# Value rows of a cross-attention block: all of them in fp32r, by way of device memory

## The diff under test

- All 8 units of V' of a quad (2 halves of the keys x 4 groups of 4 heads) are row units in split fp32r, from ct_hi, ct_lo, n_hi and n_lo. The fp32 units and the tile n_w are gone.
- The columns of the context are ordered key outer, sequence inner, so that a row unit comes out in the order of a contiguous block of memory. K' is put back in the old order by ScalarE's evacuation, which reads PSUM with a stride of 4 elements.
- Each row unit is saved to a device memory tensor v_mem by one DMA of 256 KB (8 a quad), and the whole V' of a quad is read into vp by one DMA of 2 MB, after the attention of the quad before. The last quad is read in two parts.
- The fill of a period is 8 K' units and the 8 V' units of the next quad, in the order of FILL.
- VectorE sums the context after the softmax sums; GpSimd's subtraction of the maxima is split in two with the exponent of the second layer norm between them. The order at the end and some banks are changed to suit.

```diff
-        v_rows = [sb(f"v_rows{i}", [P, QB, D]) for i in range(QB)]
+        v_rows = [sb(f"v_rows{i}", [P, QB, D]) for i in range(2 * QB)]
...
-        V_UNITS, K_UNITS = QB, 8
+        V_UNITS = K_UNITS = 8
...
+        END_BANK = (3, 6, 7, 0, 1, 2, 3, 6)
...
+        FILL = "k0 k1 k2 k3 k4 k5 o0 o1 o2 o3 k6 o4 k7 o5 o6 o7"
+        FIRST_FILL = [("v", 0, u) for u in range(V_UNITS)]
+
+        def fills(n):
+
+            own = FIRST_FILL if n == 0 else []
+            if makes_k(n):
+                return own + [("kv"[c == "o"], n + (c == "o"), int(u)) for c, u in (w for w in FILL.split())]
+            return own + [("v", n + 1, u) for u in range(V_UNITS) if live(n + 1)]
+
+        def evacuated(n, i):
+
+            kind, m, u = fills(n)[i]
+            return (k_evac, H + K_UNITS * m + u + 1) if kind == "k" else (rows_evac, V_UNITS * m + u + 1)
...
-            def move_rows(n, h4):
+            def save_row(n, u):
+
+                jh, h4 = u // QB, u % QB
+                if n >= 2:
+                    sp.wait_ge(vp_loaded, 16 * (n - 1))
+                sp.wait_ge(rows_evac, V_UNITS * n + u + 1)
+                sp.dma_start(v_mem[n % 2, h4 * R:(h4 + 1) * R, :, jh, :], v_rows[u][:, :, :].rearrange("p a e -> p (a e)")).then_inc(rows_saved[u], 16)
+
+            def load_v(n):
 
                 if n and n < LAST:
                     sp.wait_ge(attn_ready, n)
-                sp.wait_ge(rows_evac, QB * n + h4 + 1)
-                for b in range(QB):
-                    sp.dma_start(vp[last(n)][h4 * R:(h4 + 1) * R, b, 0, :, :],
-                                 v_rows[h4][b * R:(b + 1) * R, :, :]).then_inc(vp_moved[h4], 16)
+                for u in range(V_UNITS):
+                    sp.wait_ge(rows_saved[u], 16 * (n + 1))
+                sp.dma_start(vp[last(n)].rearrange("p b c a e -> p (b c a e)"),
+                             v_mem[n % 2].rearrange("p b c x -> p (b c x)")).then_inc(vp_loaded, 16)
 
             for n in PERIODS:
                 g, r = n // 2, n % 2
                 if live(n, 2):
                     turn_hid(n - 2)
+                if n == 0:
+                    for u in range(V_UNITS):
+                        save_row(0, u)
                 if live(n):
-                    move_rows(n, 0)
-                    if r == 1 and g + 2 < GROUPS:
-                        load_ctx(g + 2)
-                    for h4 in range(1, QB):
-                        move_rows(n, h4)
-                if live(n) and r == 1 and g + 2 < GROUPS:
-                    load_xt(g + 2)
-                if live(n, 2):
-                    store(n - 2)
+                    load_v(n)
                 if makes_k(n) and r == 0:
                     if g:
                         sp.wait_ge(x1_done, 2 * g)
                     sp.dma_start(x_res[(g + 1) % 2][:], x[g + 1]).then_inc(xres_loaded[(g + 1) % 2], 16)
+                if r == 1 and g + 2 < GROUPS:
+                    load_xt(g + 2)
+                elif g + 2 < GROUPS:
+                    load_ctx(g + 2)
+                if live(n + 1):
+                    for u in range(4):
+                        save_row(n + 1, u)
+                if live(n, 2):
+                    store(n - 2)
+                if live(n + 1):
+                    for u in range(4, V_UNITS):
+                        save_row(n + 1, u)
             turn_hid(LAST - 3)
-            for n in (LAST - 1, LAST):
-                for h4 in range(QB):
-                    move_rows(n, h4)
+            load_v(LAST - 1)
+            for jh in range(2):
+                for u in range(QB * jh, QB * jh + QB):
+                    save_row(LAST, u)
+            for jh in range(2):
+                for u in range(QB * jh, QB * jh + QB):
+                    sp.wait_ge(rows_saved[u], 16 * (LAST + 1))
+                sp.dma_start(vp[1][:, :, jh, :, :].rearrange("p b a e -> p b (a e)"),
+                             v_mem[LAST % 2, :, :, jh, :]).then_inc(vp_end, 16)
             store(LAST - 3)
...
-            def v_tiles(n, b, dst):
-
-                col = (n % 2 * 4 + 2) * P // 2 + b * R
-                for h4 in range(QB):
-                    t = mm(dst[h4 * R:(h4 + 1) * R, :], ct[n // 2 % 2][:, col:col + R], heads_of(n_w, h4),
-                           start=True, stop=True)
-                t.then_inc(v_ready, 1)
-
-            def v_row_unit(n, h4, dst):
-
-                par, cols = n // 2 % 2, slice(n % 2 * 2 * P, n % 2 * 2 * P + P)
-                hi, lo = heads_of(n_hi, h4), heads_of(n_lo, h4)
+            def v_unit(n, u, dst):
+
+                par, col = n // 2 % 2, (2 * (n % 2) + u // QB) * P
+                cols = slice(col, col + P)
+                hi, lo = heads_of(n_hi, u % QB), heads_of(n_lo, u % QB)
                 mm(dst, ct_hi[par][:, cols], hi, start=True, stop=False)
                 mm(dst, ct_lo[par][:, cols], hi, start=False, stop=False)
                 mm(dst, ct_hi[par][:, cols], lo, start=False, stop=True).then_inc(rows_ready, 1)
...
-            def fill_v(n, b):
-                if b == 0:
-                    pe.wait_ge(ctx_loaded[n // 2 % 2], 16 * (n // 4 + 1))
-                if n == LAST:
-                    pe.wait_ge(*((v_evac, V_UNITS * n - 1), (v_evac, V_UNITS * n), (rows_evac, QB * n + 1),
-                                 (rows_evac, QB * n + 2))[b])
-                elif n == LAST - 1:
-                    if b == 0:
-                        pe.wait_ge(rows_evac, QB * n + 4)
-                    elif b == 1:
-                        pe.wait_ge(h_step, H_STEPS * (n - 2) + 4)
-                    elif b == 3:
-                        pe.wait_ge(biased, 3 * LAST + 2)
-                elif b == 0:
+            def fill(n, i):
+
+                i += len(FIRST_FILL) if n == 0 else 0
+                if i >= len(fills(n)):
+                    return
+                kind, m, u = fills(n)[i]
+                if i >= 4:
+                    pe.wait_ge(*evacuated(n, i - 4))
+                elif i < 2:
                     pe.wait_ge(biased, 3 * n + 2)
-                elif b == 2:
+                elif i == 2:
                     pe.wait_ge(biased, 3 * n + 3)
-                elif b == 3 and n:
-                    pe.wait_ge(rows_evac, QB * n + 4)
-                v_tiles(n, b, banks[v_bank(n, b)])
-
-            def fill_k(n, u):
-                if not makes_k(n):
-                    return
-                if u == 0 and n % 2 == 0:
-                    pe.wait_ge(ctlo_ready, n // 2 + 2)
-                if u < 4 and n == 0:
-                    pe.wait_ge(rows_evac, u + 1)
-                elif u < 4:
-                    pe.wait_ge(v_evac, V_UNITS * n + u + 1)
+                elif n:
+                    pe.wait_ge(*evacuated(n - 1, len(fills(n - 1)) - 1))
+                if kind == "k":
+                    if u == 0 and m % 2 == 0:
+                        pe.wait_ge(ctlo_ready, m // 2 + 2)
+                    k_unit(8 * (m % 2) + u, (m // 2 + 1) % 2, banks[i % 4])
                 else:
-                    pe.wait_ge(k_evac, H + K_UNITS * n + u - 3)
-                k_unit(8 * (n % 2) + u, (n // 2 + 1) % 2, banks[u % 4])
-
-            def fill_rows(n, h4):
-
-                if n == 0:
-                    pe.wait_ge(n_lo_done, h4 + 1)
-                    pe.wait_ge(v_evac, h4 + 1)
-                elif n < LAST:
-                    pe.wait_ge(k_evac, H + K_UNITS * (n - 1) + h4 + 5)
-                elif h4 < 2:
-                    pe.wait_ge(biased, 3 * n + 2 + h4)
+                    v_unit(m, u, banks[i % 4])
...
+            def fill_end(n, u):
+
+                if u >= 6:
+                    pe.wait_ge(rows_evac, V_UNITS * n + u - 5)
+                elif u >= 3:
+                    pe.wait_ge(biased, 3 * n + 2 + u // 5)
+                elif u:
+                    pe.wait_ge(h_step, H_STEPS * (n - 3) + 4)
                 else:
-                    pe.wait_ge(v_evac, V_UNITS * (n - 1) + h4 - 1)
-                v_row_unit(n, h4, banks[row_bank(n, h4)])
+                    pe.wait_ge(*evacuated(n - 2, len(fills(n - 2)) - 1))
...
-                    pe.wait_ge(rows_evac, QB * n + 2)
+                    pe.wait_ge(*evacuated(n - 1, len(fills(n - 1)) - 3))
...
+                if n == LAST:
+                    pe.wait_ge(vp_end, 32)
+                else:
+                    pe.wait_ge(vp_loaded, 16 * (n + 1))
...
-                fill_v(n, 0)
-                fill_v(n, 1)
-                fill_v(n, 2)
-                fill_v(n, 3)
                 if n == 0:
-                    for h4 in range(QB):
-                        fill_rows(0, h4)
-                fill_k(n, 0)
-                fill_k(n, 1)
-                fill_k(n, 2)
-                fill_k(n, 3)
+                    for i in range(-V_UNITS, 0):
+                        fill(0, i)
+                for i in range(0, 8):
+                    fill(n, i)
                 if n == 0:
                     sum_n()
                 if live(n, 1):
```

(196 more changed lines are left out.)

39 lines of the change are left out of this document (15 added, 24 removed).

## The computation

```
def attn(q, k, v, Wq, Wk, Wv, Wo, bo, mask):            # 16 heads of 64, DIM 128, B 128, N 64
    dots = einsum('bhid,bhjd->bhij', heads(q @ Wq), heads(k @ Wk)) * 64 ** -0.5
    dots = where(mask, -max, dots); dots = where(causal, -max, dots)
    out = einsum('bhij,bhjd->bhid', softmax(dots), heads(v @ Wv))
    return merge(out) @ Wo + bo
x = x + attn(layernorm(x), ctx, ctx, ...)               # x, ctx: (128, 64, 128) fp32
x = x + ffn(layernorm(x))                               # ternary weights, int8-like activations, inner 512
```

## Where the time went without the edit

| what | value |
|---|---|
| time, median of 3 | 697.3 us |
| profiled execution, its own time and its span | 696.44 us, 694.6 us |
| PE busy, mean granted clock | 670.0 us (96%), 0.99 |
| DVE / ACT / POOL busy | 538.7 / 488.2 / 350.1 us |
| share of PE in the chain that ended last | 91% |
| DMA queue q1 | 61.83 MB, 36.4% of the 16 engines' span |
| vp<-v_rows (two tiles of destination) | 512 DMAs, 64 KB each, 2.0 us to landing |

### Its profile

How to read it: one execution, slowest core, us unless ns; L and a number is a source line. 1 busy time by engine, 2 the same in 40 slices (tenths; PEclk the granted TensorE clock), 3 DMA queues, 4 the chain that set the end, 5 groups by cost and what they waited for, 6 DMA issues and landing times.

```text
span 694.6 us, 18984 instructions
## 1 busy us (share of the span) xinstructions
PE 670.0 (96%) x7235; PEld 450.7 (65%) x7266; DVE 538.7 (78%) x1398; ACT 488.2 (70%) x864; POOL 350.1 (50%) x357
## 2 busy tenths in 40 slices
PE   8999999999999999999999999999999999999963
PEld 5576766677666667666666767666676766667451
DVE  5667878777788777787877778787777887787976
ACT  5768767767866767876676787667678667768543
POOL 0536554554555555455455455546454554644541
PEclk9999999999999999999999999999999999999995
DMA  8023433333433434343333334343333433332421
GB/s 267 2 77 92 99 86 85 86 96 88 109 100 74 95 77 102 84 115 78 97 88 82 103 86 110 81 92 86 85 100 92 110 74 96 86 82 72 99 60 38
DMA packets 71834, 63.04 MB, mean 91 GB/s; under 512 B 43584, under 2 KB 47936, under 8 KB 71744
## 3 DMA queue, kind: packets, MB, share of 16 engines
q1 hardware_dynamic: 71744, 61.83, 36.4%
HBM read 15.91 MB, written 4.19 MB: 29 GB/s over the span
## 4 chain that ended last, share of the span: by engine, by line
PE 91%; DVE 3%; issue 2%; POOL 2%; DMA 1%; ACT 0%; POOLq 0%; SPq 0%; DVEq 0%
PE ps_up L460 8%; PE ps_up L344 7%; PE ps_a L485 7%; PE ps_b L571 6%; PE ps_up L333 5%; PE ps_up L334 4%; PE ps_up L335 4%; PE ps_kv L344 4%; PE ps_low L344 4%; PE ps_a L489 4%; PE ps_low L470 4%; PE ps_u L553 2%; PE ps_up L352 2%; PE ps_up L354 2%; PE ps_up L353 2%
## 5 line engine op out<-in xcount | busy, mean ns | idle before, releaser
L665 ACT ACTIVATE vp<-ps_up 128x512 f32<-128x512 f32 x61 | 36.4, 597 | 134.5 <-PE ps_up L344 134.5
L1192 POOL TENSOR_TENSOR prob_up<-prob_up,row_rec 128x512 f32<-128x512 f32 x62 | 63.8, 1051 | 125.3 <-DVE row_rec L975 125.3
L1178 POOL TENSOR_TENSOR hid_b<-hid,neg_round 128x512 bf16<-128x512 f32 x62 | 63.1, 1039 | 94.8 <-ACT hid L665 94.8
L1183 POOL TENSOR_TENSOR prob_up<-prob_up,row_max 128x1024 f32<-128x1024 f32 x31 | 59.3, 1913 | 61.0 <-DVE row_max L960 61.0
L1024 DVE SCALAR_TENSOR_TENSOR gated<-gated,ps_g 128x512 f32<-128x512 f32 x60 | 41.2, 687 | 54.3 <-ACT gated L749 53.3
L953 DVE SCALAR_TENSOR_TENSOR prob_up<-ps_up,rs,bias_up 128x512 f32<-128x512 f32 x62 | 43.7, 747 | 45.3 <-PE ps_up L460 45.3
L665 ACT ACTIVATE kp<-ps_up 128x512 f32<-128x512 f32 x124 | 71.0, 605 | 10.1 <-PE ps_up L335 7.5
L485 PEld LDWEIGHTS ps_a<-vp,prob_t 128*32 128x32 f32 x1984 | 55.3, 110 | 19.0 <-issue 17.9
L460 PE MATMUL ps_up<-kp,xt 128*32 128x256 f32 (+1 forms) x768 | 61.9, 454 | 0.0
L344 PE MATMUL ps_up<-n_w,ct 128*32 128x512 f32 x504 | 60.2, 593 | 0.9 <-DVE prob_up L953 0.9
L485 PE MATMUL ps_a<-vp,prob_t 128*32 128x128 f32 x1984 | 59.9, 273 | 0.8 <-ACT prob_t L665 0.8
(11 more groups left out here) (257 smaller groups left out, 1806.5 us busy)
## 6 DMA issues: line engine op xcount, KB each, us to landing
vp<-v_rows SPq DMA_DIRECT2D x496, 64.0 KB, 2.0
ct<-in_ctx_t SPq DMA_DIRECT2D x16, 256.0 KB, 2.9
x_res<-in_x SPq DMA_DIRECT2D x16, 256.0 KB, 2.8
xt<-in_x_t SPq DMA_DIRECT2D x16, 256.0 KB, 3.2
out<-x SPq DMA_DIRECT2D x32, 128.0 KB, 2.4
kp<-v_rows SPq DMA_DIRECT2D x16, 64.0 KB, 2.0
hid_t<-hid_b SPq DMA_TRANSPOSE x62, 2.9
kp<-in_wk SPq DMA_DIRECT2D x2, 256.0 KB, 4.0
```

Of the source, the lines that this page charges most:

```text
L665: copy = lambda dst, src, **kw: nc.scalar.activation(dst, src, ACT.Copy, **kw)
L1178: p.tensor_tensor(hid_b[:, c, :], hid[0][:, c, :], neg_round[:].broadcast_to([P, F]), ALU.add).then_inc(hb_ready, 1)
L1183: p.tensor_tensor(up, up, top[:, 0, :].rearrange("p (c h o) -> p c h o", c=1, o=1) .broadcast_to([P, 2, H, R]), ALU.subtract).then_inc(shi ...
L1192: p.tensor_tensor(up[:, half, :, :], up[:, half, :, :], rows(rec[:, 0, :], H, R), ALU.mult).then_inc(normed, 1)
```

## Forecast, written ahead of the run

TensorE was taken to bound the periods. 697.3 us less 25 us saved on V' units, plus 5 us (about 4 us taken back, 1 us at the end), gave 677 us, range 670 to 692.

## Timing with the edit

| | before | after |
|---|---|---|
| median of 4 runs | 697.19 us (696.67 to 698.23) | 686.12 us (685.42 to 687.98) |
| profiled execution: its time, its span | 696.44, 694.6 us | 685.87, 684.1 us |

The account below looks back on a forecast made before the run.

Parts of the forecast that it names:

- Main cause: TensorE bounds the periods, 20.35 of 20.40 us busy; fp32r units replace the plain fp32 form of half of V'.
- The size of the saving: Four V' units on TensorE go from 3.54 to 2.76 us, 0.78 us less in each of 32 quads, 25 us.
- The softmax chain: A shorter fill needs the softmax sooner, with GpSimd's normalising before the transposes of the probabilities; about 4 us taken back.
- The reordering: GpSimd's split subtraction and VectorE's later context sum pull the softmax work forward, but not fully in every period.
- The DMA engines: 4.9 MB per quad at 289 GB/s takes 17 us of a 19.7 us period; fits with little room.
- The outcome in which the transfers bind: Transfers reach only 200 GB/s, 4.9 MB take 24.5 us, periods become DMA bound, about 800 us; slower had chance 0.10.
- The start: First quads: the 0.78 us saving was counted in each of 32 quads, with no separate term for the first period.
- The end: At the kernel's end, a possible wait of 1 us for the last rows' way through memory.
- The sum: Whole kernel: 697.3 - 25 + 5 = 677 us.

## Looking back

### Why the prediction was right in direction and mechanism, and the gain half as large

The forecast was 677 us (670 to 692) and the kernel took 686.12 us, 11.1 us less than before. That is 1.6%; where a change under 2% counts as the same, the forecast had given this outcome a chance of 0.03, and 0.87 to a gain beyond it.

**Main cause, right.** The forecast said that TensorE binds every period and that units of V' in three fp32r passes cost it less than plain fp32, and that is where the gain came from. With that replacement alone in the kernel before, the transposes of xq (the input of the feed-forward part) that follow the units started 11.01 us into the period and not 11.67, 0.66 us earlier, and as much in the other periods. With the whole change the 29 periods from quad 1 to quad 30 fell from 591.35 to 579.16 us, 12.2 us, which is the gain: the start lost 2.7 us and the end gave back 1.0.

**The size of the saving, wrong.** It was taken as 0.78 us a period from 3.54 us for four fp32 units. That stretch holds 0.11 us which is no unit's: from one fp32 unit to the next it is 0.86 us, but from the last to the first fp32r unit 0.97 us. After the change the same 0.11 us stands behind the attention. The true term is 0.66 us, 3.5 us less over 29 periods. The Trainium skill, "TensorEngine Tiling (Array Packing)", section Key Properties, says that changing the tiling mode drains TensorE. The trace agrees that a switch between weights 32 and 128 columns wide has a price: 0.97 and 0.99 us at a switch against 0.86 and 0.88 us without one. The change from fp32 to fp32r at the same places costs nothing: behind transposes of the same width the first fp32r pass takes 0.23 us.

**The softmax chain, right as a mechanism, too small.** The forecast took back about 4 us, as a shorter fill would need the softmax sooner. The waits took 6.4 us, 0.22 us in each of 29 periods. Without the new orders on VectorE and GpSimd, the fp32r units alone brought the periods only to 20.34 and 20.02 us, from 20.41 and 20.40. With them they are 20.01 and 19.92 us. The difference between the 0.66 us saved and the 0.44 us that arrived, on average of a period, is 0.22 us:

- 0.09 us: the eighth unit waits for a bank. ScalarE evacuates the fourth unit behind the exponential of the lower half, which waits for GpSimd's second subtraction (337.42 + 1.05 = 338.47 us; the exponential starts at 338.51). The new order on GpSimd made this wait: with the old one the transposes of xq start 11.02 us into the period and not 11.10.
- 0.045 us: in even periods VectorE's sum of the context, 0.52 us, moved ahead of the add that frees the transposes' bank. With the sum one step later the even periods fell from 20.01 to 19.92 us.
- about 0.05 us: normalising. With the transposes freed from it the odd periods fell from 19.92 to 19.87 us. In even ones the context sum hides it; with that sum moved they take 19.92 us as well, so it is counted there too, though no run has both edits.
- the rest, some 0.03 us, was not isolated.

**The reordering, over-credited.** The forecast said that splitting GpSimd's subtraction and the later context sum pull the chain forward. The later sum did: in even periods normalising began 13.87 us into the period with all orders old, and 13.55 us with only GpSimd's order old, as in odd periods, which have no such sum (13.53). The split lets VectorE begin to normalise x 0.87 us earlier in the period, but the two operations then take 1.33 us and not 0.60, since the first ends only when GpSimd's subtraction beside it has ended; the chain gains 0.14 us. With only that order undone the kernel took 690.05 us, 4 us more.

**The DMA engines, right that it fits, wrong on how narrowly.** The forecast had 17 us of transfer in a 19.7 us period at 289 GB/s. Measured were 5.0 MB a period at a share of 0.70, and 331 GB/s during the 2 MB read. With the traffic cut from 251 to 57 GB/s two periods took 39.94 us, the same to 0.01 us. The outcome in which the transfers bind, 800 us, was never near.

**The start, missed.** The forecast counted the saving for all 32 quads. But the V' units of a quad are now all made one period ahead, so the first period has 24 units where it had 20, and took 24.28 us and not 22.67. The scores of quad 0 began 1.1 us later, at 25.36 us; they now wait for the low part of n, whose last piece VectorE ends at 25.21 us; no run isolated it. Quad 1 begins 2.7 us later in all.

**The end, near.** One microsecond was allowed for the last rows' way through memory. TensorE waits 2.46 us for them, and with those transfers thinned the end shortened by 1.1 us, from 55.3 to 54.2. The end as a whole is 1.0 us shorter than before, with four units fewer in it; where the rest of their time went stays open.

**The sum.** It had 25 - 5 = 20 us, and the profiled executions lie 10.5 us apart. Of the missing 9.5 us, 3.5 are the price of a unit, 2.4 the waits beyond the 4 us allowed, 0.6 the first of the 29 periods, which gained less, and 3.0 the start and the end, where three quads' saving less 1 us was forecast (1.3 us faster) and 1.7 us slower was measured.

### What to carry to other kernels

When a group of operations is replaced, price one operation by the distance to a neighbour of its own kind; the distance to the next kind holds a switch that stays. When the binding engine gets faster, list the next release on every chain within the gain: here three waits of 0.05 to 0.1 us, on three engines, took a third of the saving. And when work is moved one period ahead in a pipeline, the first period gets it on top, which a saving per quad times all quads does not see.

### What the runs showed of the hardware

- VectorE's tensor_scalar on fp32 in SBUF (128x128) took 0.35 us beside GpSimd's small exponent (128x2), and 1.07 us when it started 0.07 us after GpSimd's tensor_tensor of 128x512 on other tiles: it ended 0.08 us after that one, which took its usual 1.05 us. The next tensor_scalar took 0.34 us again. So it looks held until GpSimd was done, not run at a lower rate. The whole kernel's sum for this line went from 21.3 to 42.5 us, which is more than VectorE's growth of 13 us in all. The Trainium skill, "GPSIMD Engine Reference", section Specifications, says that GpSimd's SBUF interfaces are shared with VectorE, with contention for instructions in a 2-port performance mode or with two SBUF inputs. The trace agrees that there is contention, 1.07 us against 0.35; which mode the tensor_scalar ran in, no run shows.
- DMA traffic of 251 GB/s in place of 57 GB/s did not change one engine's busy time by more than 0.05 us in 40 us.
- ScalarE's evacuation from PSUM with a stride of 4 elements took 597 ns on average, as the contiguous one did (605 ns).
- TensorE's clock fell behind idleness in the kernel's end, but not in every execution: behind 2.80 us it was granted 0.50 of full speed (1.2 of 2.4 GHz) in one, behind 2.81 us 1.00 in another. After 4.48 us of idleness a stretch had a granted clock of 0.62 (between the two levels) and a group of 64 small matmuls took 3.64 us, not 1.96. The ends of these kernels differ by more than some edits gain, so the periods have to be compared by themselves.
